# Another order of bank uses and of VectorE's list in a two-layer encoder kernel, with the flag of the wide path loaded once

### Which function is being tuned?

```python
x = _layernorm(x + _L0_attn_ref(x, ...))
x = _layernorm(x + _L0_ffn_ref(x, ...))
# layer 1, attention, 16 heads of 8 columns
q, k, v = (_split_heads(_lora_linear(x, W, A, B), b, n) for ... )
attn = softmax(einsum('bhnd,bhmd->bhnm', q, k) * SCALE)
out = einsum('bhnm,bhmd->bhnd', attn, v)
x = _layernorm(x + _lora_linear(out, Wo, Ao, Bo, bias=bo))
# layer 1, experts
tokens = _layer_norm(inputs, ln_gamma, ln_beta)
logits = tokens @ gate_weight.T
top1 = argmax(logits); weight = softmax(logits)[top1]
rank = position of the token within its expert; keep = rank < CAPACITY
h = gelu(dispatch @ wi[e]); expert_out = h @ wo[e]
x = _layernorm(inputs + (inputs + weight * expert_out[top1, slot]))
```

### What was edited?

The pieces between the steps come in another order: the query projection directly behind the key projection (steps 1 and 2, before 1 and 4), the transposed attention and the output projection at 4, 5, 6 (before 6, 7, 8), the feed-forward product at 7, 8 (before 9, 10), the bound at 9, the values at 10 and 11 (before 11, 12 and 13), the first output half at 12 (before 14), the count at 14 (before 15). VectorE's list follows it, with the values copied around `center` and ahead of `measure_ffn`, the choice of experts ahead of `decide`, and the default rows behind the assignment. The flag of the next batch is loaded once, behind the values product of step 14, and one branch holds the maxima and the first scores. ScalarE takes the gate's exponential behind exponential 24 instead of 30.

```diff
--- before.py
+++ after.py
@@ -766,10 +766,8 @@
             def project(b, n):
 
                 pe.wait_ge(x2T_copied, b + 1)
-                if n == 0 and early(b, 2) and not early(b, 1):
+                if n == 0 and not early(b, 1):
                     pe.wait_ge(part_done[1][1], b + 1)
-                elif n == 0 and not early(b, 1):
-                    pe.wait_ge(attn_done, HALVES * (b - 1))
                 dst = misc if n else work(b, 1)
                 nc.tensor.matmul(dst, w1T[:, n, :], x2T[:], start=True, stop=True).then_inc(qk_ready[n], 1)
 
@@ -811,7 +809,7 @@
                 elif near_last(b):
                     pe.wait_ge(place1_done, 2 * b)
                 else:
-                    pe.wait_ge(part_done[1][1], b + 3)
+                    pe.wait_ge(part_done[0][1], b + 3)
                 pe.wait_ge(oT_copied, HALVES * b + half + 1)
                 for t in range(NT):
                     last = nc.tensor.transpose(misc[:, t * P:(t + 1) * P], oT[:, half, t * P:(t + 1) * P], ident[:])
@@ -819,8 +817,6 @@
 
             def turn_attn(b):
 
-                if b < BATCH - 2:
-                    pe.wait_ge(part_done[0][1], b + 3)
                 pe.wait_ge(attn_done, HALVES * (b + 1))
                 for t in range(NT):
                     last = nc.tensor.transpose(misc[:, t * P:(t + 1) * P], attn[:, t, :], ident[:])
@@ -885,6 +881,14 @@
                     if not shifted and j % 2:
                         last.then_inc(s1_ready, 1)
 
+            def add_shift(b, par, u):
+                for j in range(HPG):
+                    rows = slice(QUAD * j, QUAD * j + PARTS)
+                    last = nc.tensor.matmul(score_bank(par, u, j), shift_k[rows, :], shift_q[rows, u // NT, :],
+                                            start=False, stop=True, tile_position=(QUAD * j, 0))
+                    if j % 2:
+                        last.then_inc(s1_ready, 1)
+
             def scores(b, par, u, flag):
 
                 g, mt = u // NT, u % NT
@@ -895,12 +899,7 @@
                 wait(pe, exp1_done, UNITS * b + 2 * u - 1)
                 with pe.If(flag == 1):
                     quad(b, par, u, True)
-                    for j in range(HPG):
-                        rows = slice(QUAD * j, QUAD * j + PARTS)
-                        last = nc.tensor.matmul(score_bank(par, u, j), shift_k[rows, :], shift_q[rows, g, :],
-                                                start=False, stop=True, tile_position=(QUAD * j, 0))
-                        if j % 2:
-                            last.then_inc(s1_ready, 1)
+                    add_shift(b, par, u)
                 with pe.Else():
                     quad(b, par, u, False)
 
@@ -927,31 +926,39 @@
                 wait_apart(pe, wide_ready, b + 1)
                 return pe.value_load(wide[0:1, par:par + 1], min_val=0, max_val=1)
 
-            def begin(b, par):
-
-                wait_apart(pe, stack_loaded[par], STACK_LOADS * loads(b, par))
-                flag = read_flag(b, par)
+            def first_scores(b, par, flag):
+
                 with pe.If(flag == 1):
                     largest(b, par)
+                    quad(b, par, 0, True)
+                    add_shift(b, par, 0)
                 with pe.Else():
+                    if not is_first(b):
+                        wait(pe, exp1_done, UNITS * b - 1)
+                    quad(b, par, 0, False)
                     pe.sem_inc(max1_ready, HEADS * NT)
                     pe.sem_inc(shiftT_ready, 1)
-                scores(b, par, 0, flag)
+
+            flags = {}
 
             def attend(b, par):
 
                 if is_first(b):
-                    begin(0, 0)
-                flag = read_flag(b, par)
+                    wait_apart(pe, stack_loaded[0], STACK_LOADS * loads(0, 0))
+                    flags[0] = read_flag(0, 0)
+                    first_scores(0, 0, flags[0])
                 for v in range(last_step + 1):
                     if v < last_step:
-                        scores(b, par, v + 1, flag)
+                        scores(b, par, v + 1, flags[b])
                     elif not is_last(b):
-                        begin(b + 1, 1 - par)
+                        first_scores(b + 1, 1 - par, flags[b + 1])
                     if v:
                         outputs(b, par, v - 1)
                     elif not is_first(b):
                         outputs(b - 1, 1 - par, last_step)
+                    if v == last_step - 1 and not is_last(b):
+                        wait_apart(pe, stack_loaded[1 - par], STACK_LOADS * loads(b + 1, 1 - par))
+                        flags[b + 1] = read_flag(b + 1, 1 - par)
                     between(b, par, v)
                 if is_last(b):
                     outputs(b, par, last_step)
@@ -963,29 +970,31 @@
                     turn_x2(b + 1, 1 - par)
                 elif v == 1 and prep:
                     project(b + 1, 1)
+                elif v == 2 and prep:
+                    project(b + 1, 0)
                 elif v == (3 if prep else 2) and post:
                     turn_out(b - 1, HALVES - 1)
-                elif v == 4 and prep:
-                    project(b + 1, 0)
-                elif v == (6 if prep else 3) and post:
+                elif v == (4 if prep else 3) and post:
                     turn_attn(b - 1)
-                elif v in ((7, 8) if prep else (4, 5)) and post:
-                    project_out(b - 1, v - 7 if prep else v - 4)
-                elif v == 9 and ahead:
+                elif v == (5 if prep else 4) and post:
+                    project_out(b - 1, 0)
+                elif v == (6 if prep else 5) and post:
+                    project_out(b - 1, 1)
+                elif v == 7 and ahead:
                     turn_xq(b + 2)
-                elif v == 10 and ahead:
+                elif v == 8 and ahead:
                     feed(b + 2)
+                elif v == 9 and prep:
+                    bound_scores(b + 1)
+                elif v == 10 and prep:
+                    values(b + 1, 0)
                 elif v == 11 and prep:
-                    bound_scores(b + 1)
-                elif v in (12, 13) and prep:
-                    values(b + 1, v - 12)
-                elif v == 14 and prep:
+                    values(b + 1, 1)
+                elif v == 11 and is_last(b):
+                    count(b - 1)
+                elif v == 12:
                     turn_out(b, 0)
-                elif v == 12 and is_last(b):
-                    count(b - 1)
-                elif v == 13 and is_last(b):
-                    turn_out(b, 0)
-                elif v == 15 and post and prep:
+                elif v == 14 and post and prep:
                     count(b - 1)
 
             def layer1(b, par):
@@ -1433,59 +1442,52 @@
                     largest(0, 0)
                 if prep:
                     copy_x2T(b + 1)
-                if prep:
                     split(b + 1, 1)
+                    split(b + 1, 0)
                 if post:
                     normalize(b - 1, HALVES - 1)
+                if prep:
+                    bound_inputs(b + 1)
+                if post:
+                    copy_attnT(b - 1)
                 if ahead:
                     quantize(b + 2)
-                if prep:
-                    split(b + 1, 0)
                 if post:
-                    copy_attnT(b - 1)
                     add_attn(b - 1, 1 - par, 0)
-                if is_last(b):
                     add_attn(b - 1, 1 - par, 1)
                     measure_attn(b - 1, 1 - par)
-                copy_half(b, 0)
-                if post and prep:
-                    add_attn(b - 1, 1 - par, 1)
-                if prep:
-                    bound_inputs(b + 1)
                 if ahead:
                     copy_xqT(b + 2)
-                if post and prep:
-                    measure_attn(b - 1, 1 - par)
+                copy_half(b, 0)
                 if ahead:
                     scale_ffn(b + 2)
-                if post:
-                    center(b - 1, 1 - par)
-                if prep:
-                    decide(b + 1, 1 - par)
-                if ahead:
-                    measure_ffn(b + 2)
                 if post:
                     logits(b - 1)
                     choose(b - 1)
                 if prep:
+                    decide(b + 1, 1 - par)
                     copy_values(b + 1, 1 - par, 0)
+                if post:
+                    center(b - 1, 1 - par)
+                if prep:
                     copy_values(b + 1, 1 - par, 1)
                 if is_last(b):
                     assign(b - 1)
+                if ahead:
+                    measure_ffn(b + 2)
+                normalize(b, 0)
                 if post:
                     tokens(b - 1)
                     norm_attn(b - 1, 1 - par)
-                normalize(b, 0)
                 if ahead:
                     norm_ffn(b + 2, par)
-                if post:
```

(8 more changed lines are left out.)

### Where does the old version spend its time?

How to read it: one execution, slowest core, us unless ns; L and a number is a source line. 1 busy time by engine, 2 the same in 40 slices (tenths; PEclk the granted TensorE clock), 3 DMA queues, 4 the chain that set the end, 5 groups by cost and what they waited for, 6 DMA issues and landing times. The chain is left out here.

```text
span 481.5 us, 9274 instructions
## 1 busy us (share of the span) xinstructions
PE 406.5 (84%) x2944; PEld 202.8 (42%) x2944; DVE 269.0 (56%) x1018; ACT 305.8 (64%) x416; POOL 137.2 (28%) x177
## 2 busy tenths in 40 slices
PE   5999998865887898898898898898899798769990
PEld 3777786643222232233232233233233232458980
DVE  0376776466225248748748848748727435640552
ACT  2666663000797698798798798798799699012330
POOL 7021212023003003323323323333322330550575
PEclk9999999896699899999999999999999799979996
DMA  7591000026667069169169159169159100105750
GB/s 203 111 310 49 22 0 2 2 79 135 115 142 101 19 153 116 47 181 127 46 183 125 42 163 133 40 168 130 34 161 133 32 2 1 28 23 113 217 169 30
DMA packets 38747, 46.83 MB, mean 97 GB/s; under 512 B 8064, under 2 KB 28436, under 8 KB 36896
## 3 DMA queue, kind: packets, MB, share of 16 engines
q1 hardware_dynamic: 36640, 42.99, 42.8%
q0 software_dynamic: 2048, 3.07, 1.9%
HBM read 28.26 MB, written 20.02 MB: 100 GB/s over the span
## 5 line engine op out<-in xcount | busy, mean ns | idle before, releaser
L1643 ACT ACTIVATE probs<-unit 128x1024 f32<-128x1024 f32 x256 | 245.8, 1021 | 61.5 <-PE unit L882 59.2
L918 PE MATMUL pv<-probs,v 128*32 128x512 f32 x1024 | 141.1, 620 | 2.6 <-issue 2.1
L882 PE MATMUL unit<-stack_q,stack_k 32*128 32x512 f32 x512 | 67.4, 513 | 28.3 <-ACT probs L1643 14.9
L882 PEld LDWEIGHTS unit<-stack_q,stack_k 32*128 32x128 f32 x512 | 25.6, 187 | 85.5 <-issue 81.5
L1778 POOL DMA_INDIRECT dispatch<-rows,slot x32 | 32.3, 1008 | 37.8 <-DVE rows L1386 21.7
L1760 POOL TENSOR_TENSOR rstd_t<-eps_t,half_power 128x4 f32<-128x4 f32 x8 | 8.6, 1069 | 102.7 <-DVE eps_b L1317 102.7
L571 PE MATMUL unit<-ident,identb 128*128 128x256 bf16 x232 | 34.1, 311 | 3.8 <-DVE slot L1405 2.7
L918 PEld LDWEIGHTS pv<-probs,v 128*32 128x32 f32 x1024 | 20.8, 109 | 37.2 <-issue 29.3
L571 PEld LDWEIGHTS unit<-ident,identb 128*128 128x128 bf16 x232 | 25.1, 112 | 10.7 <-DVE slot L1405 3.0
L1088 DVE TENSOR_REDUCE neg_max<-unit 128x1 f32<-128x128 f32 (+3 forms) x32 | 15.6, 487 | 17.6 <-PE unit L611 16.7
L632 PE MATMUL unit<-probs,p0T 128*128 128x128 f32 x160 | 23.9, 280 | 0.1
(11 more groups left out here) (212 smaller groups left out, 653.0 us busy)
## 6 DMA issues: line engine op xcount, KB each, us to landing
stack_k<-parts_dram_k SPq DMA_DIRECT2D x56, 128.0 KB, 5.5
stack_q<-parts_dram_q SPq DMA_DIRECT2D x56, 128.0 KB, 9.5
parts_dram_k<-parts_k SPq DMA_DIRECT2D x8, 512.0 KB, 2.9
parts_dram_q<-parts_q SPq DMA_DIRECT2D x8, 512.0 KB, 2.7
dispatch<-empty_row SPq DMA_DIRECT2D x1, 2080.0 KB, 11.7
oT<-in_L_attn_x SPq DMA_DIRECT2D x8, 256.0 KB, 3.7
wi<-in_L_ffn_wi SPq DMA_DIRECT2D x8, 256.0 KB, 3.5
wo<-in_L_ffn_wo SPq DMA_DIRECT2D x8, 256.0 KB
```

What stands on the lines that cost most here:

```text
L882: last = nc.tensor.matmul(score_bank(par, u, j), stack_k[rows, par, g, mt * P:(mt + 1) * P], stack_q[rows, par, g, :], start=True, stop=no ...
L918: last = nc.tensor.matmul(pv[QUAD * j:QUAD * (j + 1), :], v1[:, par, mt, g * HPG + j, :], probs[:, (2 * v + j // 2) % DEPTH, j % 2, :], st ...
L1643: nc.scalar.activation(probs[:, w % DEPTH, :, :], unit_of(par, w)[:], ACT.Exp).then_inc(exp1_done, 1)
```

### How fast was the old version?

| what | value |
| --- | --- |
| median of 3 runs | 485.51 us (483.41 to 489.74) |
| the profiled execution: time / span | 483.28 us / 481.5 us |
| busy share of the span: PE, PEld, DVE, ACT, POOL | 84%, 42%, 56%, 64%, 28% |
| mean granted TensorE clock | 0.952 |
| exponentials of layer 1 (ACT L1643) | 256, 245.8 us busy, 61.5 us idle before them, 59.2 us of it until PE unit L882 |

### What was expected?

In the second attention layer neither ScalarE nor TensorE alone was the limit; hand-overs cost 5 us a batch. Net 1.5 + 0.8 - 0.3 = 2.0 us over seven boundaries: 485.5 - 14 = 471.5, say 472 us, between 463 and 481 us.

### Did it help?

Run time went down by 4.9%.

| | before | after |
| --- | --- | --- |
| median, us | 487.62 (483.41 to 492.19, 4 runs) | 461.94 (460.81 to 464.25, 4 runs) |
| ratio, 95% interval | | 0.9507, [0.9413, 0.9601] |
| profiled execution: time / span, us | 483.28 / 481.5 | 462.96 / 461.2 |
| mean granted TensorE clock | 0.952 | 0.961 |
| idle before the exponentials, us | 61.5 | 41.6 |

The kernel is 5% faster. The forecast of 472 us had the direction and something over half of the size; the measured median lies 1 us under the low end of its range. The two profiled executions differ by 20.3 us, the medians by 25.7 us; the profile of before is the fastest of its four runs, so what follows explains 20 us. Every ratio in this document compares the fast runs of both kernels alone, while a median is of all runs, so a ratio need not be the quotient of two medians.

A forecast was written before the change was run, and what follows sets the result against it.

The forecast's parts named there:

- The values' wait of 1.69 us: TensorE's wait for VectorE's copy ahead of the second values product; copying the first values earlier takes 1.5 us off.
- One flag read for two: At the batch boundary, one flag read under a values run and one branch for two take off about 0.8 us.
- two waits of 0.15 us: Query projection one step behind the key projection on the same bank: some 0.15 us of wait twice, 0.3 us a batch.
- Seven boundaries at 2.0 us each: Second attention layer: net gain of 2.0 us a batch over seven boundaries, 14 us in all; stages outside untouched.
- a mean of 1.2 us: TensorE's mean idle time at the batch boundary, from 1.56 us and 0.83 us; about 0.8 us of it to go.
- The clock, which the forecast took as full: Second attention layer: ScalarE's exponentials fill 28.60 us of 35 and TensorE's matmuls 29.94 us, at full granted clock.
- The strongest way to the other side: Default rows hold the output copy 1.3 us longer, the choice holds values products 1 us: new waits exceed gains, 488 us.

The follow-up runs named there:

- with both: Kernel before with the first half of the values copied ahead of the choice and the query projection two steps earlier: 479.25 us, ratio 0.9836 [0.9778, 0.9895].

### Why the forecast had the direction and too small a size

The main cause. The gain has two parts, and the forecast had a term for neither: the queries are stored and loaded again earlier, which frees the end of every batch, and the rest of the new order then shortens the batches, for which the early store only makes room. Before the change the end of a batch was held by a chain that no row of TensorE names: the split queries are stored to DRAM and loaded again in the stacked layout, and the next batch's first scores wait for them. At all seven boundaries of the kernel before, the first scores start 1.57 to 2.13 us behind the landing of the last load, and 20.8 to 22.1 us behind the queries' store. In the steady batches the store itself came 14.3 to 15.1 us behind the first scores of the batch that runs meanwhile. As long as it stays there, such a batch can hardly take less than 20.8 us more, 35.1 to 35.9 us, whatever else is taken out of it; this is an estimate from these rows. They took 35.4 to 37.2 us. The change makes the query projection in step 2 instead of 4. The store then comes 11.3 us behind the first scores (197.38 against 186.03) and 2.63 us behind that of the keys instead of 6.34 us, and the chain ends before TensorE is there.

With the whole change in place and only those stores held back to about the step at which they used to happen, the kernel took 487.28 us against 484.83 us for the kernel before, ratio 1.0027 [0.9986, 1.0069], where the change itself took 461.94 us. The early stores are therefore necessary for the gain. How much of it they make by themselves, this run does not tell: its store came 1 us later in the batch than in the kernel before, its wait for the stacks stands a step earlier, and behind its gaps the clock fell (mean 0.938, against 0.952 before).

They are not sufficient. With the earlier query projection alone the kernel took 482.12 us, ratio 0.997 [0.9887, 1.0052], although the loads then landed 3.9 us or more ahead of their use. What each combination left of a steady batch (mean of the four between the first scores of batches 2 and 6, one profiled execution each):

| kernel | steady batch, us | profiled execution, us |
| --- | --- | --- |
| before | 36.3 | 483.3 |
| flag read once | 37.2 | 482.6 |
| values copied first | 37.5 | 488.9 |
| query projection early | 37.3 | 482.3 |
| values first and queries early | 36.1 | 479.9 |
| the same two, flag read once | 35.8 | 471.8 |
| the whole order, flag read twice | 34.1 | 467.3 |
| the whole change | 34.0 | 463.0 |
| the whole change, stores held back | 37.7 | 485.1 |

The three parts together (early queries, values first, flag read once) bring 11.5 of the 20.3 us between the profiled executions: 8.9 us in the first two batches, 3.1 us behind the first scores of the last batch and only 2.0 us in the four steady ones, less what the start and batch 6 lost. The other 8.8 us come only with the rest of the order, 7.2 us of them as 1.8 us in each steady batch. There TensorE's waits for VectorE at the end of a batch, 0.73 and 0.67 us, are gone.

1. The values' wait of 1.69 us was to give back 1.5 us a batch. The wait went, as forecast. But as a term of a sum it failed: with the values copied first and nothing else changed, its total fell from 9.0 to 1.6 us and the kernel took 489.4 us, ratio 1.0174 [0.9967, 1.0382]. TensorE came to the boundary earlier and waited there instead, up to 3.84 us. In the kernel before, from the queries' store (210.49) to the next first scores (231.46) is 20.97 us, and that stretch holds the values' wait of 1.6 us and a gap of 0.83 us. Without both it would be 18.5 us, but the last load lands only 19.4 us behind the store (229.89). The waits hid the chain.

2. One flag read for two was to give back 0.8 us a batch. The same: alone the kernel took 484.19 us, ratio 1.0017 [0.9955, 1.008]; with the values copied first and the queries early in place it took 6.1 us off (479.25 to 473.18 us). But on top of the whole order, where it stands in the change, it took 0.06 us off a steady batch (34.09 to 34.03 us): with the order alone the boundary gap was already down to 0.32 to 0.35 us in the steady batches. So this term of the forecast was not paid by the flag; the order paid nearly all of the 2.3 us of a steady batch.

3. The earlier query projection was taken only as a cost, two waits of 0.15 us. This is the step that failed. Its cost was read well (0.17 us ahead of the projection), its benefit not at all: the forecast followed the bank and VectorE's list and did not ask what the split feeds. The steps with the parts' stores and the stack loads were in the profile: 56 stack_q loads with a median of 9.5 us from issue to landing. Between the first scores of batches 2 and 6 a batch took 36.3 us before (195.51 to 340.86) and 34.0 us after (186.03 to 322.16), 2.3 us less where 2.0 was forecast. TensorE's rows at both ends, before and then after:

```profile
195.51 0.50 PE L882 MATMUL unit<-stack_q,stack_k 32*128 32x512 f32 x4 [0.33 <-issue]
...
340.86 0.50 PE L882 MATMUL unit<-stack_q,stack_k 32*128 32x512 f32 x4 [1.44 <-ACT probs L1643]
```

```profile
186.03 0.51 PE L878 MATMUL unit<-stack_q,stack_k 32*128 32x512 f32 x4
...
322.16 0.51 PE L878 MATMUL unit<-stack_q,stack_k 32*128 32x512 f32 x4
```

That nearness was luck: each of the two forecast terms alone left a steady batch at 37.5 us (values) and 37.2 us (flag), and both of them with the early queries at 35.8 us. The rest came from moves of the order for which the forecast had no term.

4. Seven boundaries at 2.0 us each. Here is the rest of the size. The gap ahead of batch 1 was 3.33 us and that ahead of batch 7 2.39 us, while the forecast took a mean of 1.2 us from two steady ones. By the starts of first scores batch 0 went from 39.4 to 35.1 us and batch 1 from 37.6 to 33.3 us, 4.3 us each; the last batch, up to the transpose of its last output, from 35.8 to 33.9 us, where the forecast had nothing; the stage started 0.8 us earlier; batch 6 gained nothing (35.3 and 35.7 us). Together 20.2 of the 20.3 us between the profiled executions. The missed terms are thus the first two batches (2.3 us each over the forecast) and the last; batch 6 fell short of its 2.0 us.

5. The clock, which the forecast took as full, was full only in the steady stretch it looked at. Behind the two long gaps of before it was not. Windows view of the kernel before, behind the first scores of batches 1 and 7:

```profile
158.00:163.00 5.00, 4.89 (x32) 1.21 (x32) 0.51 (x1) 3.88 (x4) 0.00 (x0) 0.66 0.01 3
...
376.00:386.00 10.00, 9.73 (x70) 2.86 (x70) 2.59 (x13) 7.47 (x8) 4.39 (x5) 0.66 0.13 38
```

and of the kernel after, at the same places of the work:

```profile
157.00:163.00 6.00, 5.83 (x40) 1.45 (x37) 2.90 (x6) 4.61 (x6) 0.00 (x0) 1.00 0.20 79
357.00:367.00 10.00, 8.70 (x86) 2.58 (x78) 3.87 (x17) 9.79 (x11) 5.27 (x6) 1.00 0.14 39
```

A granted clock of 0.66 means that TensorE ran a good two thirds of that stretch at the lower level, 1.2 GHz; a values product took 1.94 us instead of 1.06 us. The last batch had no other gap of half a microsecond between its first scores and its last output in either kernel but one of 0.57 us, so its 1.9 us are put down to this; that is argued from the rows, as the clock was not changed alone. The section "HAM oscillation — how this bites in real kernels" of "TensorE: Matmul & The Clock Gate", in the Trainium skill, describes the same pattern: a wait for DMA between bursts of matmuls sends the clock back to half, and the next burst starts slow. The traces agree in part: the stretches at 0.53 to 0.66 shown here stand behind gaps of 2.39, 2.79 and 3.33 us. But with the flag's part alone a gap of 2.78 us ahead of the last batch was followed by 10 us at 1.00, so a gap of this length lowers the clock in some places and not in others.

6. The strongest way to the other side, the copy of the output bank held 1.3 us longer behind the default rows and the values held by the choice, came only in part: TensorE's wait for it grew by 0.2 us (0.61 to 0.81 us) in the batch shown, and is 1.1 us in a later one, and the values did not wait.

What stays open. With values first, queries early and the flag read once the kernel took 473.18 us, 11 us more than the whole change (the two were measured apart). TensorE's waits of 0.73 and 0.67 us for VectorE, which the whole change does not have, make 6.5 us over five boundaries; that the free step between the late pieces takes them away is argued from the rows and was not run alone. The held-back stores also held back the loads of the keys, which stand behind them in the queue; of the two, the queries landed last (at one boundary at 229.28, the keys at 222.11), but neither was held back alone.

The kernel after has one gap of 1.26 us in the middle of a values product, where no semaphore is waited for (start 355.44). It ends 1.5 us behind the end of a 16 KB transfer of the queue that the profile calls instruction (352.27 to 353.94). The DMA view of 352 to 354 us has it:

```profile
q8 instruction: 1, 0.02, 5.2%
```

The other gaps of over 1.2 us in the middle of a batch, eight in five of the other kernels (2.73 us with the order alone, 1.70 and 1.83 us with the queries early, 1.83 and 2.32 us with both), also end 1.3 to 1.7 us behind the end of such a transfer; all eight also end within 0.4 us of the landing of a stack load, the one of 1.26 us does not. Most such transfers are followed by no gap. That TensorE waited for its next instructions there, held up beside the loads, is one reading and was not tested. It is also a rival for part of the two long gaps of the kernel before, which end 2.0 and 1.7 us behind such a transfer; what speaks for the stacks there is that all seven boundaries keep the same distance from the landing, 1.57 to 2.13 us, while their distance from the transfer runs from 1.4 to 3.2 us.

### What carries over to other kernels?

When a kernel waits for "issue" at the start of each batch, follow the data of that start through the DMA queue: measure from the store to the first use, and compare it with the same stretch without the waits that you mean to remove. If what is left is shorter than the chain, the gain is zero until the chain's first link moves, and moving it looks like a mere reordering. To test such a chain, put its delay back into the finished kernel: that tells whether it is necessary. It does not tell how much of the gain it makes; for that, compare a steady batch over all the combinations.

### What did the runs show of the hardware?

- The chain from the queries' stores (512 and 256 KB) to stacked queries used by a matmul took 19.3 to 22.8 us where TensorE waited for it. Sixteen loads of 128 KB are issued over 9.2 us (5.50 and 3.66 us for eight each), and a stack_q load lands a median of 9.5 us behind its issue (page of before). "DMA: Bandwidth & Descriptors" of the Trainium skill, in the section "Anatomy of one DMA — SWDGE (gpsimd) path", gives about 2.0 us of fixed time for one transfer, most of it the receipt of the last write. That figure is fitted for single transfers on the gpsimd path, while the loads here are issued on SyncE's queue, one behind the other; they show 9.5 us, and the measured number decides.
- Where a gap ahead of busy matmuls was followed by a stretch at the lower clock, the late landing cost more than its wait: 2.79 us of gap and then two products 0.9 us longer each.
